# A relational graph network: the last group's 1344 edges in tiles of 127, 120, 112 and 96 rows

### Which function is being tuned?

```python
def _rgcn_layer(x, W, b, src, dst, edge_type, num_nodes):
    xt = jnp.einsum('ni,rio->rno', x, W)
    msg = jax.nn.relu(xt[edge_type, src] + b)
    return jax.ops.segment_sum(msg, dst, num_segments=num_nodes)
...
h = _rgcn_layer(x, W0, b0, src, dst, edge_type, x.shape[0])
h = _rgcn_layer(h, W1, b1, src, dst, edge_type, x.shape[0])
...
x = x + _L0_gnn_ref(_layernorm(x, axis=-1), ...)
x = x + _L0_ffn_ref(_layernorm(x, axis=-1)[None], ...)[0]
```

### Which lines change?

The same 1344 edges lie in the same eleven tiles (0 to 9, and 12), but tiles 0 to 7 hold 127, tile 8 holds 120, tile 9 holds 112 and tile 12 holds 96. The three edge lists of this group are loaded in four pieces each instead of two. Its gathers and its matmuls take only the rows in use.

```diff
     last_tiles = (*range(rest_tiles), (half_quads - 1) * QUAD)
+    heights = {**{t: 127 for t in range(8)}, 8: 120, 9: 112, last_tiles[-1]: 96}
...
-                sp.dma_start(tile[:, first:first + rest_tiles],
-                             values[start:start + rest_tiles * P].rearrange("(p t) -> p t", t=rest_tiles)
-                             ).then_inc(s_edges, 16)
-                sp.dma_start(tile[0:rest % P, first + last_tiles[-1]:first + last_tiles[-1] + 1],
-                             values[start + rest_tiles * P:edges].rearrange("(p t) -> p t", t=1)
-                             ).then_inc(s_edges, 16)
+                for t, of, height in ((0, 8, heights[0]), (8, 1, heights[8]), (9, 1, heights[9]),
+                                      (last_tiles[-1], 1, heights[last_tiles[-1]])):
+                    sp.dma_start(tile[0:height, first + t:first + t + of],
+                                 values[start:start + of * height].rearrange("(p t) -> p t", t=of)
+                                 ).then_inc(s_edges, 16)
+                    start += of * height
...
-            pool.wait_ge(s_edges, 16 * 12)
+            pool.wait_ge(s_edges, 16 * 18)
...
-            def gather(table, slot, half, t, semaphore):
+            def gather(table, slot, half, t, semaphore, height=P):
                 pool.indirect_dma_start(
-                    out=messages[:, slot, :], out_offset=None, in_=table,
-                    in_offset=bass.IndirectOffsetOnAxis(ap=rows_now[:, half, t:t + 1], axis=0)
+                    out=messages[0:height, slot, :], out_offset=None, in_=table,
+                    in_offset=bass.IndirectOffsetOnAxis(ap=rows_now[0:height, half, t:t + 1], axis=0)
                 ).then_inc(semaphore, 16)
...
-                                gather(table, h * TILES + t, h, t, s_gathered[q])
+                                gather(table, h * TILES + t, h, t, s_gathered[q],
+                                       heights[t] if tiles is last_tiles else P)
...
-                            last = mm(ps_sum[h][:, 0:dim], onehot[:, h, t, :], messages[:, h * TILES + t, :],
+                            rows = slice(0, heights[t] if tiles is last_tiles else P)
+                            last = mm(ps_sum[h][:, 0:dim], onehot[rows, h, t, :], messages[rows, h * TILES + t, :],
```

More of the change, by code:

```diff
@@ L381, in _ @@
                 first = full_groups * TILES
-                sp.dma_start(tile[:, first:first + rest_tiles],
-                             values[start:start + rest_tiles * P].rearrange("(p t) -> p t", t=rest_tiles)
-                             ).then_inc(s_edges, 16)
-                sp.dma_start(tile[0:rest % P, first + last_tiles[-1]:first + last_tiles[-1] + 1],
-                             values[start + rest_tiles * P:edges].rearrange("(p t) -> p t", t=1)
-                             ).then_inc(s_edges, 16)
+                for t, of, height in ((0, 8, heights[0]), (8, 1, heights[8]), (9, 1, heights[9]),
[4 more added lines that the diff above has]
+                    start += of * height
+                assert start == edges
             def load_edges(tile, values, first, last):
```

### Where does the old version spend its time?

One profiled execution on the slowest core, in us unless ns is written; L12 is line 12 of the kernel. 1 busy time (PEld: TensorE's weight loads), 2 busy tenths in 40 slices (PEclk: granted clock), 3 DMA queues, 4 the chain that ended last, 5 costly groups with the idle time before them and its releaser, 6 DMA issues.

```text
span 4746.0 us, 33265 instructions
## 1 busy us (share of the span) xinstructions
PE 3237.9 (68%) x9533; PEld 2134.3 (45%) x9533; DVE 1310.9 (28%) x2427; ACT 520.0 (11%) x941; POOL 3275.9 (69%) x3150
## 2 busy tenths in 40 slices
PE   8996767666677667676666666666666666666668
PEld 3444444444444444444444444444444444444447
DVE  6662212121212122222222232323232323232332
ACT  3440000000000000000010100110011001100110
POOL 2006777777777777777767777777777777777750
PEclk9997777787777787877887877777787777777879
DMA  8334333333343334333333333333333333333325
GB/s 221 150 143 140 125 115 124 126 123 116 124 126 124 117 123 126 124 123 117 124 114 101 103 105 102 103 104 103 103 103 103 103 102 103 104 103 103 103 86 167
DMA packets 237107, 560.66 MB, mean 118 GB/s; under 512 B 93434, under 2 KB 110946, under 8 KB 224803
## 3 DMA queue, kind: packets, MB, share of 16 engines
q0 software_dynamic: 150048, 409.93, 29.2%
q1 hardware_dynamic: 79998, 144.14, 8.5%
q10 hardware_dynamic: 7044, 6.40, 0.4%
HBM read 437.97 MB, written 122.28 MB: 118 GB/s over the span
## 4 chain that ended last, share of the span: by engine, by line
POOL 50%; PE 22%; issue 19%; DMA 6%; DVE 3%; POOLq 0%; DVEq 0%; ACT 0%; SPq 0%; ACTq 0%
POOL messages L518 50%; PE ps_q L1102 11%; PE ps_sum L1162 8%; DMA messages<-table,rows_now 6%; PE ps_q L1342 2%; DVE h_block L894 1%; DVE carry L896 1%; DVE rows_now L815 1%; DVE h_block L888 0%; PE ps_tr L1088 0%; POOLq L304 0%; DVEq L815 0%; PE ps_q L1205 0%; DVE xn L755 0%; DMA bias<-in_L_gnn_b 0%
## 5 line engine op out<-in xcount | busy, mean ns | idle before, releaser
L518 POOL DMA_INDIRECT messages<-table,rows_now x3126 | 3250.9, 1040 | 1000.7 <-issue 950.3
L1162 PE MATMUL ps_sum<-messages,onehot 128*128 128x256 f32 x6252 | 2173.1, 510 | 1401.4 <-DMA messages<-table,rows_now 1396.8
L1162 PEld LDWEIGHTS ps_sum<-messages,onehot 128*128 128x128 f32 x6252 | 1521.8, 254 | 2015.2 <-DMA messages<-table,rows_now 1526.4
L1102 PE MATMUL ps_q<-w_rel,x_t 128*128 128x512 f32 x1568 | 705.7, 603 | 0.6 <-ACT x_t L574 0.6
L765 DVE TENSOR_TENSOR table_out<-ps_q,bias 128x512 f32<-128x512 f32 x392 | 266.1, 689 | 762.0 <-PE ps_q L1102 762.0
L888 DVE TENSOR_TENSOR h_block<-ps_sum,carry 128x256 f32<-128x256 f32 x98 | 41.6, 425 | 1567.1 <-PE ps_sum L1162 1567.1
L1102 PEld LDWEIGHTS ps_q<-w_rel,x_t 128*128 128x128 f32 x1568 | 307.1, 198 | 345.4 <-issue 337.0
L816 DVE TENSOR_TENSOR onehot<-iota,edge_col 128x2048 f32<-128x2048 f32 x196 | 449.6, 2294 | 0.0
L589 ACT ACTIVATE table_out<-table_out 128x512 f32<-128x512 f32 x392 | 246.3, 628 | 752.3 <-DVE table_out L765 752.3
L894 DVE TENSOR_TENSOR h_block<-h_block,ps_sum 64x256 f32<-64x256 f32 x98 | 41.6, 425 | 819.3 <-PE ps_sum L1162 819.3
L574 ACT ACTIVATE x_t<-ps_tr 128x192 f32<-128x192 f32 x195 | 53.2, 273 | 1410.2 <-PE ps_tr L1088 1393.2
(11 more groups left out here) (158 smaller groups left out, 957.9 us busy)
## 6 DMA issues: line engine op xcount, KB each, us to landing
table<-table_out SPq DMA_DIRECT2D x96, 1024.0 KB, 4.2
messages<-table,rows_now POOLq DMA_INDIRECT x3126, 2.7
w_rel<-slice_weights_t SPq DMA_DIRECT2D x50, 256.0 KB, 3.7
slice_weights_t<-weights_t SPq DMA_DIRECT2D x49, 256.0 KB, 2.0
out<-table_out ACTq DMA_DIRECT2D x48, 128.0 KB, 3.3
res<-in_x SPq DMA_DIRECT2D x3, 1536.0 KB, 9.7
w_rel<-in_L_gnn_W SPq DMA_DIRECT2D x16, 256.0 KB, 4.8
table<-table_out SPq DMA_DIRECT2D x4, 512.0 KB, 2.6
```

The source lines that it names most:

```text
L518: pool.indirect_dma_start(out=messages[:, slot, :], out_offset=None, in_=table, in_offset=bass.IndirectOffsetOnAxis(ap=rows_now[:, half, t ...
L1102: last = mm(ps_q[c][:, :], x_t[:, slot, k * P:(k + 1) * P], w_rel[:, k, c * bank:(c + 1) * bank], start=(k == 0), stop=(k == 1))
L1162: last = mm(ps_sum[h][:, 0:dim], onehot[:, h, t, :], messages[:, h * TILES + t, :], start=(t == 0), stop=(t == tiles[-1]))
```

### What were the times without the change?

| what | before |
|---|---|
| time, median of 2 runs | 4754.77 us (4751.85 to 4757.7) |
| the profiled execution, span | 4746.0 us |
| PE busy | 3237.9 us (68%) |
| GpSimd (POOL) busy | 3275.9 us (69%), 3250.9 of it in 3126 gathers |
| VectorE (DVE) busy | 1310.9 us (28%) |
| ScalarE (ACT) busy | 520.0 us (11%) |
| chain that ended last | POOL 50%, PE 22%, issue 19%, DMA 6%, DVE 3% |
| mean granted clock of PE | 0.808 |

### What was expected?

The prediction took GpSimd issuing gathers, about 1.25 us a step, as the bound; 0 to 2 us saved, against at most about 2 us for added list loads, gave 4755 us, no visible change, range 4746 to 4768.

### Did it help?

Change in run time: +0.69%.

| what | before | after |
|---|---|---|
| time, median of 2 runs each | 4754.77 us | 4786.61 us (4786.06 to 4787.16) |
| ratio to before | | 1.0069, 95% interval 1.005 to 1.0088 |
| the profiled execution, span | 4746.0 us | 4785.1 us |
| GpSimd busy in 3126 gathers | 3250.9 us | 3276.4 us |
| PE idle, waiting for gathers to land | 1396.8 us | 1430.8 us |

The kernel is 32 us slower by the medians and 39 us in the two profiled executions. The interval of the ratio lies above 1, and the change is within 2%.

A forecast was written before the change was run, and what follows sets the result against it.

The forecast's parts named there:

- Shorter gathers cost no more: GpSimd's gather stream: same number of gathers, 22 of 3126 shorter; at most 0.5 us saved per layer by rows.
- The last landing gets some tenths shorter: End of each layer: a tile of 96 rows instead of 128 could shorten the 2.7 to 2.9 us landing by some tenths.
- The way to the other side: Short gathers land later or issue in 3 us: 2 to 4 us more on each of 22, about 4820 us; no separate chance.
- the added list loads: SyncE's queue: twelve small edge-list loads instead of six, ahead of later node loads and table stores; at most about 2 us.
- the matmuls over 127 rows: PE: a matmul over 127 rows streams the same 256 columns, so PE gains nothing.

### Why was the prediction wrong?

The forecast was 4755 us, no visible change, in a range of 4746 to 4768. The kernel took 4786.61 us, 1.0069 times the time before (1.005 to 1.0088).

**The main cause.** An indirect gather of 127 rows runs on one DMA engine, as the number of engines used is the largest divisor of the row count up to 16, and 127 is a prime. At the end of each layer the instructions of seven such gathers (tiles 0 to 6) are 1.6 us longer each, and the eighth (tile 7), on which the matmul engine (PE) waits, lands 7 us later. With the gathers of tiles 0 to 7 alone put back to 128 rows, everything else as changed, the kernel took 4753.45 us, 1.0007 times the time before (0.9997 to 1.0018). With 126 rows in these tiles, which 14 divides, it took 4756.55 us (1.0011). The DMA queue of the gathers had 7680 packets more after the change, 480 for each of 16 gathers of 127 rows. In the trace's records small packets of 16 and 12 bytes are new (7444 and 240 of them): by their number and size, for each such gather 15 idle engines got 508 bytes, 127 entries of 4 bytes. The Trainium skill (DMA: Bandwidth & Descriptors, "Why a DMA increments its semaphore by 16 and not by 1") states this divisor rule and names 127 partitions with one engine. This case's packets agree with it: a profile with gathers of eleven heights from 109 to 128 rows had 3040 packets more than before, as worked out by the rule.

**"Shorter gathers cost no more": the step that failed.** I took the number of gathers as what counts and priced one at 0.94 us or less, with 0 to 2 us saved. A gather of 127 rows took 2.54 us, 1.6 us more than one of 128. Seven of them stand ahead of tile 7 on the path in each layer, so they cost 2 x 7 x 1.6 = 22 us; in the profiles tile 7's gather started 10.8 us later after tile 0's in layer 1 and 11.4 us later in layer 2.

**"The last landing gets some tenths shorter": wrong in sign.** I named the tile of 96 rows for it, but the landing on the path is that of tile 7, the last of the eight: three gathers are issued behind it. The time from the start of its gather to PE's release went from 2.69 and 2.87 us to 9.65 and 10.01 us. A full tile's 128 KB are carried by 16 engines in two packets of 4096 bytes each. Of 127 rows one engine carries 32 packets, 30 more; the trace records 0.159 us for most of them, so 4.8 us more, behind an instruction that is 1.6 us longer. This estimate of 6.4 us is most of the 7.0 and 7.1 us measured. With tile 7 alone gathered with 127 rows the kernel took 4765.72 us, 14 us more than before: this cost by itself, twice.

**The way to the other side was near the right one, mis-sized and given too little chance.** I named an uneven division among the 16 engines as the strongest way to a slower kernel, and put 2 to 4 us on each of 22 gathers, 4820 us. By the packets 127 rows aren't divided at all, and 120 rows, which 16 doesn't divide either, cost nothing like it. The instruction's 1.6 us fell on 16 of the 22 (those of 120, 112 and 96 rows took 0.92 to 0.98 us, as 15 and 16 engines share them), and the late landing only once per layer, as the others overlap with the next instructions. Even so I left it outside the range, which ended at 4768. No row of before had a gather of another height than 128, so the profile bore out neither way; the range should have said so.

**Right:** the added list loads and the matmuls over 127 rows together cost nothing that can be told from none (both are in the 1.0007 above). The change was within 2%.

**A small rest.** In this pair of profiles PE's work behind tile 7 took longer too: the sums and the table part at the end of layer 1 11.55 us where they had taken 10.30, the sums at the end of layer 2 5.78 where 4.97. That is 2 us of the 39. The granted clock, PEclk, was lower around this work. At the end of layer 1 before:

```profile
core 0: us, PE busy (x) PEld busy (x) DVE busy (x) ACT busy (x) POOL busy (x), PEclk, DMA share, GB/s
2462.00:2474.00 12.00, 11.39 (x30) 6.46 (x30) 3.23 (x6) 2.52 (x4) 1.46 (x2) 0.89 0.11 31
```

and after, while PE waited for tile 7 and then at the same work:

```profile
2470.00:2481.00 11.00, 4.19 (x11) 3.00 (x11) 0.00 (x0) 0.22 (x1) 6.39 (x5) 0.50 0.29 72
2481.00:2495.00 14.00, 12.84 (x30) 7.24 (x30) 3.61 (x6) 2.52 (x4) 0.00 (x0) 0.80 0.01 6
```

The clock stood at 0.50, the lower level of 1.2 GHz, when the data came. PE had been idle for 16.06 us and, after 3.75 us of sums and a short transpose, for 6.70 us more. That the longer waits lowered the clock isn't shown: with tiles of 126 rows, where the last landing took 2.80 us, the same sums and table part took 11.70 us, with a clock of 0.50 from 2465 to 2475 us.

### What carries over to other kernels?

The height of an indirect gather sets how many DMA engines it uses and not only how much it moves: keep it divisible by 16 or a number near it, or pad it with rows that nobody reads, as 128 rows were faster here than 127 by 1.6 us per instruction and some 7 us at the last landing. The heights that cost next to nothing here had 11 to 16 engines, and 119 rows with 7 little (an instruction of 1.08 us). Where a change makes a transfer "only smaller", ask what its new count divides by, look for a profile row of that very shape, and if there is none, widen the range to the priced rival. Packets that rise while bytes don't were the sign here that the division had changed.

### What did the runs show of the hardware that was not expected?

- The time of the gather's instruction went with the number of entries that it writes if each of the 16 engines, idle or not, gets as many as the busiest: 16 x rows/k, where k is the largest divisor of the rows up to 16. 128 rows (128 entries) took 0.94 us, 125 (400) 1.20, 124 (496) 1.29, 122 (976) 1.70, 109 (1744) 2.32, 127 (2032) 2.55 us. From the first to the last that is 0.85 ns per entry, and by it 122 rows would take 1.66 us. (123 rows, 656 entries, took 1.39 us in one layer and 1.85 us in the other, where some instructions of any height were 1 to 2 us longer.)
- Idle engines aren't left alone: each gets as many 4-byte entries as the busy one has rows. For 127 rows that is 127 x 4 = 31 x 16 + 12 bytes; 16 gathers with 15 idle engines each make 7440 packets of 16 bytes and 240 of 12, and two gathers of 120 rows with one idle engine each make 4 more of 16 bytes. The trace after has 7444 and 240.
- The instructions of 126, 121, 120 and 119 rows are hardly longer than that of 128 (0.97 to 1.08 us against 0.94); from 125 rows (1.20 us, a largest divisor of 5) the cost grows as the divisor falls.
